# Residual and bias moved into the first output product, the mask into the gelu's result

**Profiler page.** How to read it: one execution, slowest core, us unless ns; L and a number is a source line. 1 busy time by engine, 2 the same in 40 slices (tenths; PEclk the granted TensorE clock), 3 DMA queues, 4 the chain that set the end, 5 groups by cost and what they waited for, 6 DMA issues and landing times.

```text
span 70.2 us, 1317 instructions; the slowest of 8 cores (69.4 to 70.2 us)
## 1 busy us (share of the span) xinstructions
PE 61.3 (87%) x436; PEld 36.5 (52%) x436; DVE 47.6 (68%) x121; ACT 39.1 (56%) x144; POOL 27.0 (38%) x41
## 2 busy tenths in 40 slices
PE   5999997799978899997998999997998998988530
PEld 1334657466644477433752797784555544345300
DVE  0084989697999689969499835568898944092340
ACT  0710339999996869843493211999999411031200
POOL 6421022998989994040000300058858600003000
PEclk9999999999999999999999999999999999999999
DMA  0999999997998100000000000000000000000003
GB/s 5 281 96 161 231 390 410 384 175 106 252 284 321 72 8 0 0 0 0 9 0 0 0 0 0 0 0 0 9 0 0 0 0 0 0 0 0 0 31 118
DMA packets 2247, 5.87 MB, mean 84 GB/s; under 512 B 385, under 2 KB 833, under 8 KB 1986
## 3 DMA queue, kind: packets, MB, share of 16 engines
q1 hardware_dynamic: 1952, 5.65, 30.1%
q10 hardware_dynamic: 290, 0.15, 0.7%
HBM read 5.54 MB, written 0.26 MB: 83 GB/s over the span
## 4 chain that ended last, share of the span: by engine, by line
PE 52%; DVE 26%; ACT 8%; issue 5%; POOL 3%; DVEq 1%; ACTq 0%; POOLq 0%
PE SC L215 9%; PE SC L191 9%; PE PT L234 6%; PE SC L338 6%; DVE probt L693 4%; DVE nmax L682 4%; PE O L279 3%; PE O L322 3%; ACT prob L491 3%; PE A L279 2%; DVE bn L617 2%; POOL rs L878 2%; PE PT L471 2%; PE SC L394 2%; PE A L322 2%
## 5 line engine op out<-in xcount | busy, mean ns | idle before, releaser
L493 ACT ACTIVATE prob<-SC,nmax 128x128 f32<-128x128 f32 x32 | 11.3, 458 | 2.8 <-DVE nmax L682 2.8
L682 DVE TENSOR_REDUCE nmax<-SC 128x4 f32<-128x512 f32 x16 | 10.7, 683 | 3.2 <-PE SC L215 3.1
L878 POOL TENSOR_TENSOR rs<-ve,halfm 128x1 f32<-128x1 f32 x4 | 2.5, 622 | 20.5 <-DVE ve L621 20.5
L491 ACT ACTIVATE prob<-SC,nmax 128x128 f32<-128x128 f32 x32 | 9.2, 468 | 2.0 <-DVE nmax L682 2.0
L883 POOL TENSOR_TENSOR prob<-prob,prec 128x512 f32<-128x512 f32 x7 | 7.2, 1040 | 7.9 <-DVE prec L687 7.9
L234 PE MATMUL PT<-w,prob 128*128 128x128 f32 x56 | 9.1, 285 | 0.9 <-POOL prob L883 0.4
L693 DVE COPY probt<-PT 128x512 f32<-128x512 f32 x14 | 9.5, 679 | 0.4 <-PE PT L234 0.3
L493 ACT ACTIVATION_READ_ACCUMULATOR prob<-SC,nmax 128x1 f32 x32 | 9.3, 299 | 0.0
L234 PEld LDWEIGHTS PT<-w,prob 128*128 128x128 f32 x56 | 5.9, 140 | 4.9 <-ACT prob L491 1.7
L191 PE MATMUL SC<-warm_src 128*128 128x512 bf16 x19 | 7.2, 539 | 0.9 <-POOL warm_src L920 0.9
L215 PE MATMUL SC<-k,q 64*128 64x256 f32 x32 | 4.3, 399 | 0.5 <-ACT prob L491 0.5
(11 more groups left out here) (170 smaller groups left out, 113.8 us busy)
## 6 DMA issues: line engine op xcount, KB each, us to landing
wf<-in_wf SPq DMA_DIRECT2D x2, 512.0 KB, 9.2
wq<-in_wq SPq DMA_DIRECT2D x1, 1024.0 KB, 11.3
wo<-in_wo SPq DMA_DIRECT2D x1, 1024.0 KB, 15.6
wkv<-in_wkv SPq DMA_DIRECT2D x1, 512.0 KB, 10.9
wlow<-in_wlow SPq DMA_DIRECT2D x1, 272.0 KB, 15.5
x<-in_x SPq DMA_DIRECT2D x1, 256.0 KB, 2.9
ctxn<-in_ctxn SPq DMA_DIRECT2D x1, 256.0 KB, 9.2
ctxt<-in_ctxt SPq DMA_DIRECT2D x1, 256.0 KB, 11.0
```

The lines of the kernel that those rows point to most:

```text
L491: last = act.activation(out, src, ACT.Exp, bias=nmax[:, n, h:h + 1])
L493: last = act.activation(out, src, ACT.Exp, bias=nmax[:, n, h:h + 1], accum_out=psum_[:, n - BANKS, h:h + 1])
L682: dve.tensor_reduce(nmax[:, n, :], SC[n % S_BANKS][:, :].rearrange("p (h j) -> p h j", h=BH), AX_X, ALU.max, negate=True).then_inc(S["nmax ...
L878: pool.tensor_tensor(rs[:, n:n + 1], ve[:, n:n + 1], halfm[:, :], ALU.pow).then_inc(S["rs"], 1)
```

**Old kernel.**

- time, median of 3 runs: 72.06 us (72.03 to 72.08)
- time of the profiled execution: 72.0 us
- span of its slowest core: 70.2 us (cores 69.4 to 70.2)
- busy: PE, PEld: 61.3 us (87%), 36.5 us (52%)
- busy: DVE, ACT, POOL: 47.6 us (68%), 39.1 us (56%), 27.0 us (38%)
- chain that ended last: PE 52%, DVE 26%, ACT 8%, issue 5%, POOL 3%
- mean granted TensorE clock of the cores: 0.992 to 1.000

**Reference program.**

```python
x = x + jnp.tanh(g_xattn[0]) * _L0_xattn_ref(_layernorm(x), ctx, mask, Wq, bq, Wk, bk, Wv, bv, Wo, bo)
x = x + jnp.tanh(g_ffn[0])   * _L0_ffn_ref(_layernorm(x), w, input_scale, weight_scale, output_scale)
x = x + jnp.tanh(g_xattn[1]) * _L1_xattn_ref(_layernorm(x), ctx, wq, wk, wv, wo, ln_w)   # RMS norm inside
x = x + jnp.tanh(g_ffn[1])   * _L1_ffn_ref(_layernorm(x), A, B, Wr, br)

# end of _L0_xattn_ref: 8 heads of 8, four windows of 128 positions
o = gelu(o, approximate=False)                    # 64 x 512 for one core
out = (einsum('de,bew->bdw', Wo, o) + bo[:, None]) * masks
# _L0_ffn_ref
q_in, q_w = quantize_fp8(x / input_scale), quantize_fp8(w / weight_scale)   # clip at 448, e4m3
out = quantize_fp8((q_in * input_scale) @ (q_w * weight_scale).T / output_scale) * output_scale
```

**Modification.**

- `x` is multiplied by the identity into the two halves of `Y`, and `wog` (65 rows: `wo0` and the bias, times the gate) times `g0` is added to it there.
- The gelu is taken in two halves into PSUM; VectorE multiplies it by the mask into `g0`, whose 65th row is the mask, loaded by DMA.
- Statistics are taken of `Y` in halves, and `yd`, `Y` less its mean, is the residual of the fp8 layer; GpSimd adds the mean again (`x2m`) for the third layer's residual.
- The fourth weight chunk's sizes are written to PSUM (`SIZE3`), and its rest is taken before `out0_copy(3)`.
- Two of four chunks of `WQ1_MEAN` and the copy `wmean` come after the fp8 product; fillers go from 5 and 9 to 3 and 2; `ym` comes before `k1b` and `v1` on ScalarE; three of the four chunks of the second attention's keys come after the output product.

```diff
# TensorE
+            def residual1_mm(h):
+                mm(Y[h][:, 0:HALF], ident, x[:, h * HALF:(h + 1) * HALF], start=True, stop=False)
+            def wq1_mean_mm(c):
+                pe.wait_ge(S["wq1"], c + 1)
+                last = mm(WQ1_MEAN[:, :], share[:, :], wq1[:, c, :], start=c == 0, stop=c == NCH - 1)
...
             out0_flip(WIN - 1)
+            residual1_mm(0)
             out0_back(WIN - 2)
+            out0_back(WIN - 1)
+            residual1_mm(1)
             pe.wait_ge(LD["wkv1"], 16)
             pe.wait_ge(LD["ctxt"], 16)
             keys1_mm(0)
-            out0_back(WIN - 1)
+            pe.wait_ge(S["wog"], 1)
+            pe.wait_ge(LD["maskrow"], 16)
+            for h in range(2):
+                pe.wait_ge(S["g0"], h + 1)
+                mm(Y[h][:, 0:HALF], wog[:, :], g0[:, h * HALF:(h + 1) * HALF], start=False, stop=True)\
+                    .then_inc(S["y_mm"], 1)
             for c in range(1, NCH):
                 keys1_mm(c)
-            pe.wait_ge(S["gelu"], 1)
-            pe.wait_ge(LD["wo0"], 16)
-            for h in range(2):
-                mm(Y[h][:, 0:HALF], wo0[:, :], g0[:, h * HALF:(h + 1) * HALF], start=True, stop=True)\
-                    .then_inc(S["y_mm"], 1)
...
-            for c in range(NCH):
-                pe.wait_ge(S["wq1"], c + 1)
-                last = mm(WQ1_MEAN[:, :], share[:, :], wq1[:, c, :], start=c == 0, stop=c == NCH - 1)
-            last.then_inc(S["wq1_mean"], 1)
-            warm(5, A)
+            for c in range(2):
+                wq1_mean_mm(c)
+            warm(3, A)
...
+            for c in range(2, NCH):
+                wq1_mean_mm(c)
             pe.wait_ge(LD["wlow"], 16)
...
-            warm(9, O)
+            warm(2, O)
# ScalarE
+                if c == NCH - 1:
+                    act.wait_ge(S["probt"], BANKS - 2)
+                out = wa[:, c, :] if c < NCH - 1 else SIZE3[:, :]
+                act.activation(out, wf8[:, c, :], ACT.Abs, scale=inv[:, 3:4]).then_inc(S["wa"], 1)
...
+            act.activation(wog[:, :], wo0[:, :], ACT.Copy, scale=gain[0:E0 + 1, 0:1]).then_inc(S["wog"], 1)
             act.wait_ge(S["on0t_mm"], WIN)
-            act.activation(g0[:, :], ON0T[0:E0, :], ACT.Gelu, bias=cst[0:E0, BV:BV + 1]).then_inc(S["gelu"], 1)
+            for h in range(2):
+                act.activation(G0[h][0:E0, 0:HALF], ON0T[0:E0, h * HALF:(h + 1) * HALF], ACT.Gelu,
+                               bias=cst[0:E0, BV:BV + 1]).then_inc(S["gelu"], 1)
# VectorE
             last_probt_copy(BANKS - 1)
+            last_weight_rest()
             out0_copy(WIN - 1)
...
             out0_scale(WIN - 1)
-            weight_round(NCH - 1)
+            last_weight_round()
             dve.wait_ge(LD["maskb"], 16)
+            for h, at in enumerate(halves):
+                dve.wait_ge(S["gelu"], h + 1)
+                dve.tensor_tensor(g0[0:E0, at], G0[h][0:E0, 0:HALF], maskb[:, at], ALU.mult).then_inc(S["g0"], 1)
             for h in range(2):
                 dve.wait_ge(S["y_mm"], h + 1)
-                dve.scalar_tensor_tensor(out=y0[:, at], in0=Y[h][:, 0:HALF], scalar=cst[:, BO:BO + 1],
-                                         in1=maskb[:, at], op0=ALU.add, op1=ALU.mult).then_inc(S["y0"], 1)
-            dve.scalar_tensor_tensor(out=x1[:, :], in0=y0[:, :], scalar=gain[:, 0:1], in1=x[:, :], op0=ALU.mult,
-                                     op1=ALU.add).then_inc(S["x1"], 1)
-            stats(1, x1[:, :], EPS, lim[:, L_IN2:L_IN2 + 1], ALU.add, ALU.mult)
-            dve.tensor_scalar(yd[:, :], x1[:, :], mv[:, 1, 0:1], None, ALU.subtract).then_inc(S["yd"], 1)
+                dve.bn_stats(bnx[:, h, :], Y[h][:, 0:HALF]).then_inc(S["bnx"], 1)
+            dve.bn_aggr(mv[:, 1, :], bnx[:, :, :]).then_inc(S["mv"], 1)
+            dve.tensor_scalar(ve[:, 1:2], mv[:, 1, 1:2], EPS, lim[:, L_IN2:L_IN2 + 1], ALU.add, ALU.mult)\
+                .then_inc(S["ve"], 1)
+            for h, at in enumerate(halves):
+                dve.tensor_scalar(yd[:, at], Y[h][:, 0:HALF], mv[:, 1, 0:1], None, ALU.subtract).then_inc(S["yd"], 1)
# GpSimd
             root(2)
+            pool.wait_ge(S["x2"], 2)
+            pool.wait_ge(S["mud"], 1)
+            pool.tensor_scalar(x2m[:, :], x2[:, :], mv[:, 1, 0:1], 1.0, ALU.add, ALU.mult).then_inc(S["x2m"], 1)
```

More of the change, by code:

```diff
@@ L74, in sem @@
             return ctx.enter_context(nc.semaphore(name))
-        x = sb("x", [P, DM]); mask1 = sb("mask1", [1, DM]); maskb = sb("maskb", [P, DM])
+        x = sb("x", [P, DM]); mask1 = sb("mask1", [1, DM]); maskb = sb("maskb", [E0, DM])
         cst = sb("cst", [P, NCST]); w0 = sb("w0", [P, NW0]); ctxn = sb("ctxn", [P, DM])
-        wo0 = sb("wo0", [E0, P]); wf8 = sb("wf8", [P, NCH, DM]); ctxt = sb("ctxt", [P, NCH, P])
+        wo0 = sb("wo0", [E0 + 1, P]); wog = sb("wog", [E0 + 1, P]); wf8 = sb("wf8", [P, NCH, DM]); ctxt = sb("ctxt", [P, NCH, P])
         wkv1 = sb("wkv1", [P, NCH, 2 * P]); wq1 = sb("wq1", [P, NCH, DM]); wo1 = sb("wo1", [P, NCH, DM])
@@ L95, in flamingo_block @@
         xln0 = sb("xln0", [P, DM]); q0 = sb("q0", [P, DM]); k0 = sb("k0", [P, GH, DM])
-        v0 = sb("v0", [P, WIN, GROUPS, GH, SLOT]); g0 = sb("g0", [E0, DM])
+        v0 = sb("v0", [P, WIN, GROUPS, GH, SLOT]); g0 = sb("g0", [E0 + 1, DM])
         oraw = sb("oraw", [P, WIN, P]); rec0 = sb("rec0", [P, WIN, H0]); on0 = sb("on0", [P, WIN, E0])
@@ L101, in flamingo_block @@
         prob = sb("prob", [P, P_BUFS, BH, P]); probt = sb("probt", [P, 2, BH * P])
-        y0 = sb("y0", [P, DM]); x1 = sb("x1", [P, DM]); yd = sb("yd", [P, DM]); ya = sb("ya", [P, DM]); ym = sb("ym", [P, DM]); yt = sb("yt", [P, DM])
+        yd = sb("yd", [P, DM]); ya = sb("ya", [P, DM]); ym = sb("ym", [P, DM]); yt = sb("yt", [P, DM])
         yu = sb("yu", [P, DM], BF16); yqt = sb("yqt", [P, NCH, P], BF16)
@@ L108, in flamingo_block @@
         zu = sb("zu", [P, DM], BF16); zq = sb("zq", [P, DM], BF16)
-        x2 = sb("x2", [P, DM])
+        x2 = sb("x2", [P, DM]); x2m = sb("x2m", [P, DM])
         xht = sb("xht", [P, NCH, P]); wmean = sb("wmean", [P, DM]); mud = sb("mud", [P, P])
@@ L119, in flamingo_block @@
         xo = sb("xo", [P, DM])
-        bn = sb("bn", [P, 4, 6]); mv = sb("mv", [P, 4, 2]); ve = sb("ve", [P, 4]); rs = sb("rs", [P, 4])
+        bn = sb("bn", [P, 4, 6]); bnx = sb("bnx", [P, 2, 6]); mv = sb("mv", [P, 4, 2]); ve = sb("ve", [P, 4]); rs = sb("rs", [P, 4])
         SC = [bank("SC%d" % i) for i in range(S_BANKS)]
@@ L133, in flamingo_block @@
         WO, LOWP, LS = SC[0], PT[0], SC[1]
+        SIZE3, G0 = PT[1], [SC[3], SC[2]]
         Y, YQT, Z, XHT, XLT, UP = [SC[1], SC[0]], [SC[1], PT[1]], [A, SC[2]], [SC[1], SC[0]], [A, O], [SC[2], PT[1]]
         QP1, O1 = [A, O], [A, O]
-        LD = {n: sem("ld_" + n) for n in ("x", "mask1", "cst", "w0", "ctxn", "maskb", "wf8", "wf8_late", "wo0", "ctxt", "wkv1",
+        LD = {n: sem("ld_" + n) for n in ("x", "mask1", "cst", "w0", "ctxn", "maskb", "maskrow", "wf8", "wf8_late", "wo0", "ctxt", "wkv1",
                                           "wq1", "wo1", "wlow", "wup")}
@@ L144, in flamingo_block @@
              oraw oraw_dve o0t_mm rec0 on0 on0t_mm
-             gelu y_mm y0 x1 yd ya ym yt yu yqt_mm yqt z_mm za zs zs_late zt zu zq x2
+             gelu wog g0 y_mm bnx yd ya ym yt yu yqt_mm yqt z_mm za zs zs_late zt zu zq x2m x2
              xht_mm xht q1_mm q1 o1 wo_mm x3 xlt_mm xlt low_mm lg nml el rl gup ls ls_mm lst up_mm xo out"""
@@ L175, in _ @@
             load(wq1[:, :, :], "wq1")
-            load(maskb[:, :], "maskb", t["mask1"].partition_broadcast(P))
+            load(maskb[:, :], "maskb", t["mask1"].partition_broadcast(E0))
             load(wo1[:, :, :], "wo1")
@@ L270, in values @@
                     if n == BANKS:
-                        pe.wait_ge(S["gelu"], 1)
+                        pe.wait_ge(S["gelu"], 2)
                     out = O1[pair % 2][:, 0:P]
@@ L314, in queries0_mm @@
                 mm(Q0P[n][:, at], w0[:, WQ0:WQ0 + P], xln0[:, at], start=True, stop=True).then_inc(S["q0_mm"], 1)
+            def residual1_mm(h):
[4 more added lines that the diff above has]
+                if c == NCH - 1:
+                    last.then_inc(S["wq1_mean"], 1)
             def q1_mm(rep):
@@ L520, in weight_size @@
                     act.wait_ge(LD["wf8_late"], 16)
-                act.activation(wa[:, c, :], wf8[:, c, :], ACT.Abs, scale=inv[:, 3:4]).then_inc(S["wa"], 1)
+                if c == NCH - 1:
+                    act.wait_ge(S["probt"], BANKS - 2)
+                out = wa[:, c, :] if c < NCH - 1 else SIZE3[:, :]
+                act.activation(out, wf8[:, c, :], ACT.Abs, scale=inv[:, 3:4]).then_inc(S["wa"], 1)
             act.dma_start(cst[:, :], t["cst"]).then_inc(LD["cst"], 16)
             act.dma_start(mask1[:, :], t["mask1"]).then_inc(LD["mask1"], 16)
+            act.dma_start(g0[E0:E0 + 1, :], t["mask1"]).then_inc(LD["maskrow"], 16)
             act.wait_ge(LD["cst"], 16)
@@ L556, in _ @@
```

(61 more changed lines are left out.)

**Outcome.** Faster: a run takes 1.8% less time than it did.

The kernel after takes 0.9815 of the time before, with an interval of 0.9801 to 0.9829: 72.07 us become 70.7 us, by this ratio 1.33 us less. (The median of its four executions is 70.8 us; one of them, 72.59 us with core 5 at a granted clock of 0.963 against 0.99 to 1.00 on the others, is left out of the ratio.)

What follows compares the result with a forecast made beforehand. VectorE's serial chain bounds about 25 to 31 us, then TensorE: terms sum to -1.3 us up to the root, about 0.8 us is left after the fp8 product and about 0.65 at the end: 71.4 us, range 70.8 to 72.0.

Steps and rivals of the forecast that it cites:

- The links taken out: VectorE behind the output product: the bias-and-mask pair (0.87 us) and the residual (0.76 us) leave the serial chain.
- the hidden half of the product: Output product's first half, 0.57 of 1.14 us, hidden under the masking of its second half.
- the mask product's second half: Back on the path ahead of the output product: 0.43 us, counted as one half of the old bias-and-mask pair.
- the split gelu: Gelu taken in two halves: a second fixed cost of about 0.2 us back on the path.
- the statistics of the first half: VectorE behind the output product's first half: hidden under the masking of the second half, with no size given.
- A quarter of a microsecond of delay ahead of the gelu: Earlier weight step on VectorE and residual product on TensorE, ahead of the last transposes: about 0.25 us, an estimate.
- TensorE then becomes the limit: Behind the output product (end 27.35 us), queued work brings TensorE to the yu transposes at about 31.9, data ready about 31.8.
- The x2 transposes 0.2 us late: Behind the fp8 product, the mean's other half (1.8 us) replaces seven of nine fillers; x2 transposes start perhaps 0.2 late.
- The way to slower: TensorE idles longer before the output product, clock falls to 1.2 GHz, yu transposes some 3 us later: about 74 us.

**Why the prediction was right in direction and too small.**

The prediction said 71.4 us, 0.65 us less than before, with 70.8 as the lower end of its range. The kernel took 70.7 us.

**The main cause of the outcome.** The change makes the serial stage from the gelu to the third layer's root 1.72 us shorter (14.82 to 13.10 us on all cores), because VectorE's pair for bias and mask and its residual sum no longer stand behind the output product. It does so only together with two things that make room. With VectorE's two steps on the fourth weight chunk put back ahead of the mask product (and TensorE's wait filled; the clock was 1.00 there), the kernel took 72.09 us: no gain in the time, and 0.37 us of the 1.72 left in the stage. With TensorE's old queue it took 72.95 us. And the rescheduling without the algebra was worth 0.2 us (71.83 us). No part carries the 1.33 us by itself.

**The links taken out: the sum right to 0.01 us, partly by luck.** The prediction took the two links (0.87 and 0.76 us) and the hidden half of the product (0.57) off the path, and put back the mask product's second half (0.43) and the split gelu (about 0.2): 1.57 us less. From the gelu to the root's start the traces show 0.73 + 4.07 = 4.80 before and 1.09 + 2.15 = 3.24 after: 1.56 us less. Split at the end of the output product, the two halves of this sum miss by the same amount in opposite directions. From the gelu's start to the product's end the terms gave 0.06 us more (-0.57 + 0.43 + 0.2), and the traces show 0.32 more (25.16 to 27.04 before, 25.38 to 27.58 after): the product's halves ran back to back, 1.10 us from 26.47 on, behind the mask product's first half. Its second half, done at 26.66, fell beside them and not on the path, and of the output product it hid only 0.19 us, not 0.57. From the product's end to the root the terms gave 1.63 us less, and the traces show 1.88 less (2.92 to 1.04): the statistics of the first half were taken while the second half was multiplied, which the prediction named but gave no number.

**A quarter of a microsecond of delay ahead of the gelu: wrong.** VectorE's first step on the fourth weight chunk, moved ahead, and the residual product were to delay the last transposes by about 0.25 us. They delayed them by 0.01. The weight step reads its sizes from PSUM and takes 0.68 us, not 1.06, and it falls into VectorE's wait for the last values product; the residual product falls into TensorE's wait for VectorE.

**The root: a gain not counted.** It took 0.72 to 0.73 us before and 0.56 after, on every core. Beside it VectorE subtracted the mean from an SBUF tile before, and reads PSUM after; with the old subtraction in the new schedule it took 0.72 to 0.73 us again. The Trainium skill's "GPSIMD Engine Reference", Specifications, says that GpSimd's access to SBUF is shared with VectorE and is contended by VectorE's two-port modes and by instructions with two SBUF inputs; the trace agrees, with 0.73 against 0.56 us.

**"TensorE then becomes the limit": the step that failed.** The prediction had TensorE reach the yu transposes at about 31.9 us, behind the data, and let 0.5 us of the gain go there. The start of that queue, the end of the output product at 27.35 us, was right (27.58 in a trace that is 0.22 us late). But in the trace after the transposes start at 31.35 us, 31.13 on the time scale of before, ahead of the second half of yu (ready at 31.33 on that scale), and the second pair starts 0.06 us behind its data, as it did before. The queue was sized by the durations of timeline rows, 0.83 + 1.16 + 1.8 + 0.75 = 4.54 us. In the trace after, each such row starts 0.16 us before the row ahead of it ends (the values product at 28.08, the keys product until 28.24), so durations count that time twice; the chain of waits gives what the same groups add, 0.67 + 0.89 + 1.72 + 0.65 = 3.93 us. The mean's eight products show it even in the row used (3.60 us for eight that start 0.43 us apart, 3.44 us). The chain after does run over TensorE there, as if it were the limit, but taking the three fillers out, 0.65 us of that queue, made the stage 0.01 us shorter. The queue ends just when the data come. How near the edge it is shows in the other direction: two more chunks of the mean and two more fillers made the stage 2.16 us longer, all of what they take.

**The x2 transposes 0.2 us late (0.15 in the prediction's sum): wrong, for the same reason.** The rest of the queue was done before x2, the fp8 layer's residual sum, was: from VectorE's step on the fp8 product (zs) to the third layer's root both traces show 5.31 us.

**The sum of the misses.** 0.65 us foreseen, and 0.25 for the delay, 0.17 for the root, 0.5 for TensorE and 0.15 for x2 make 1.72 us, the stage's gain. The time moved by 1.33 us. The other 0.4 us lies outside the spans of the cores, between an execution's time and the span of its slowest core. In all 26 executions of the five kernels with the change's algebra that difference is 2.08 to 2.20 us, and in 53 executions of the three kernels without it (the kernel before and the rescheduling alone, with and without two fillers) 1.75 to 1.86 us. The prediction had no term for it. Why it grew is open: the five kernels share the small load of the mask's row, the added instructions and their buffers, and none of these was taken away by itself. A later arrival of x does not explain it: the first statistics, which wait for x, start at 3.86 us on average after and at 3.62 before, but at 3.66 to 3.82 in the other kernels with the load and at 3.68 and 3.72 in the two others without it, and they lie inside the span.

**The way to slower.** The prediction named a longer wait of TensorE ahead of the output product, a clock at the lower level behind it and 3 us of loss. The change stays short of it: TensorE waits 0.48 us for the mask product after, and the profile shows 1.00 through that stretch on all cores. With a wait of 1.8 us, in the kernel with the weight step back, the clock did fall to half on six of eight cores, and the stage grew by 1.65 us more, where the prediction had 3. In one of that kernel's four executions it did not fall (71.95 us).

**What to carry to other kernels.**

To size a queue of products, take the steps between starts, or the chain of waits, not the durations of timeline rows: here the durations gave 4.54 us for a queue that takes 3.93. When links are taken out of a serial chain, look for the engine that is busy with something else at the moment the new chain wants it; here two weight steps of 1.0 us each, harmless before, took 1.35 of the 1.72 us back when they were left where they stood. And a sum that comes out right is worth splitting where the traces allow it: here two misses of about 0.25 us cancelled. And an engine that stands in the chain of waits need not limit: taking 0.65 us out of its queue is the test, and here it gave nothing.

**What the runs showed of the hardware.**

- A wait of TensorE can cost more than its length. 1.8 us without work, on all eight cores, were followed by some 3 us at the lower level (1.2 GHz) on six of eight cores, 1.65 us more in the stage; a wait of 0.55 us was followed by it on three of eight. In other executions of the same two kernels it did not come (71.95 us, and 71.96 to 72.04). With seven and with two fillers in these waits no core showed it in that stretch, on another chip, so that the fillers' part is likely but not separated from the chip's. The Trainium skill's "TensorE: Matmul & The Clock Gate", What's actually happening, says that the throttled state is the default and that activity releases it; these four traces agree, with 0.50 behind the waits and 1.00 with them filled.
- VectorE's two-input step on 128 x 512 elements with f32 result took 0.98 to 1.10 us on all cores but one, in the kernel before and in the two with the weight step back, with both inputs in SBUF beside a busy GpSimd, and 0.68 us with one of them in PSUM, also beside a busy GpSimd. The price is not that of SBUF itself: with both inputs in SBUF it took 0.69 us on the one core where it began 0.09 us before GpSimd's instruction, which then took 1.07 us instead of 0.61, and the step that writes bf16 took 0.69 us on the one core where GpSimd was idle, against 0.98 on the others.
- The root, one number for each partition, took 0.56 us, and 0.72 to 0.73 us beside a VectorE subtraction from SBUF.
